# Block loads that wait for every row and pad, and root steps moved behind the slots

**Trace summary.** One profiled execution on the slowest core, in us unless ns is written; L12 is line 12 of the kernel. 1 busy time (PEld: TensorE's weight loads), 2 busy tenths in 40 slices (PEclk: granted clock), 3 DMA queues, 4 the chain that ended last, 5 costly groups with the idle time before them and its releaser, 6 DMA issues.

```text
span 806.5 us, 18251 instructions
## 1 busy us (share of the span) xinstructions
PE 701.5 (87%) x5240; PEld 562.0 (70%) x5240; DVE 560.2 (69%) x1661; ACT 512.8 (64%) x992; POOL 347.4 (43%) x638
## 2 busy tenths in 40 slices
PE   5686767661999999999999999999999999997665
PEld 4555656551888888888887887887888888884322
DVE  3659888863566544365778778778778778777884
ACT  4677566530435633555877877877877877875865
POOL 1332667777133322454544544534534535535310
PEclk9796555555999999999999999999999999999777
DMA  7646577233669773433344434444444435434233
GB/s 253 192 143 219 186 221 229 100 122 115 163 159 205 174 130 64 68 42 61 62 80 73 81 73 74 80 74 76 84 69 76 91 62 81 73 48 74 59 65 79
DMA packets 154574, 88.31 MB, mean 109 GB/s; under 512 B 104924, under 2 KB 149615, under 8 KB 154481
## 3 DMA queue, kind: packets, MB, share of 16 engines
q1 hardware_dynamic: 139889, 67.95, 34.3%
q0 software_dynamic: 14304, 18.92, 13.8%
q10 hardware_dynamic: 288, 0.27, 0.1%
HBM read 33.50 MB, written 31.32 MB: 80 GB/s over the span
## 4 chain that ended last, share of the span: by engine, by line
PE 67%; DVE 13%; POOL 5%; issue 5%; ACT 5%; DMA 4%; SPq 1%; ACTq 0%; DVEq 0%; POOLq 0%
PE ps L1493 65%; POOL sent L643 3%; PE ps L1496 2%; DMA sent<-rows,x_slot 2%; DVE stat L1067 2%; POOL x_rows L671 1%; DMA xa<-in_x 1%; DVE hm L1355 1%; ACT xn L725 1%; DVE xa L1116 1%; ACT w1h L716 1%; ACT pr L756 1%; DMA stage<-in_L_ffn_w 1%; DVE w1l L1131 1%; DVE nt L1093 1%
## 5 line engine op out<-in xcount | busy, mean ns | idle before, releaser
L671 POOL DMA_INDIRECT x_rows<-by,meta x78 | 125.8, 1613 | 281.0 <-ACT by L864 248.7
L1493 PE MATMUL ps<-bxT,w1h 128*128 128x256 f16 x1248 | 208.5, 274 | 7.9 <-issue 7.9
L1493 PE MATMUL ps<-bxT,w1l 128*128 128x256 f16 x624 | 171.0, 274 | 0.0
L1493 PE MATMUL ps<-w2h,hidh 128*128 x624 | 170.5, 273 | 0.0
L1493 PE MATMUL ps<-w2l,hidh 128*128 x624 | 170.1, 273 | 0.0
L1493 PE MATMUL ps<-w2h,hidl 128*128 x624 | 170.1, 273 | 0.0
L853 ACT ACTIVATE hid<-ps,bcols 128x256 f32<-128x256 f32 x312 | 127.4, 469 | 50.0 <-PE ps L1493 48.0
L1269 DVE CAST hidh<-hid 128x512 f16<-128x512 f32 x156 | 69.4, 445 | 104.5 <-ACT hid L853 55.6
L1493 PEld LDWEIGHTS ps<-bxT,w1h 128*128 x1248 | 121.2, 98 | 29.4 <-issue 8.0
L1271 DVE TENSOR_TENSOR hidl<-hid,hidh 128x512 f16<-128x512 f32 x156 | 108.0, 692 | 5.4
L643 POOL DMA_INDIRECT sent<-rows,x_slot x64 | 70.4, 1100 | 40.2 <-DVE x_slot L1177 21.4
(11 more groups left out here) (201 smaller groups left out, 1283.2 us busy)
## 6 DMA issues: line engine op xcount, KB each, us to landing
stage<-in_L_ffn_w SPq DMA_DIRECT2D x32, 512.0 KB, 5.6
xa<-in_x SPq DMA_DIRECT2D x8, 512.0 KB, 4.6
x_rows<-xa SPq DMA_DIRECT2D x8, 512.0 KB, 6.3
xe_all<-x_rows SPq DMA_DIRECT2D x16, 256.0 KB, 2.9
out<-xe_all SPq DMA_DIRECT2D x16, 256.0 KB, 2.4
sent<-zrow SPq DMA_DIRECT2D x9, 265.0 KB, 2.6
xe_all<-in_L_ffn_w_gate SPq DMA_DIRECT2D x4, 512.0 KB, 5.1
xe_all<-in_L_ffn_w_up SPq DMA_DIRECT2D x4, 512.0 KB, 5.0
```

Source lines behind the costliest of these rows:

```text
L671: g.indirect_dma_start(x1_rows, bass.IndirectOffsetOnAxis(tail_ids(meta[n % 2][:], U32)[:, h, :], 0), by[:, h, :], None, compute_op=ALU.ad ...
L1493: return nc.tensor.matmul(out_, lhsT, rhs, start=first, stop=last)
```

**Starting point.**

| what | value |
|---|---|
| time, median of 3 | 808.24 us |
| profiled execution: time / span | 808.26 us / 806.5 us |
| PE / DVE / ACT / POOL busy in the span | 701.5 / 560.2 / 512.8 / 347.4 us |
| PE busy in 180 to 200 us | 3.82 of 20 us, granted clock 0.50 |
| PE busy in 200 to 220 us | 18.65 of 20 us, granted clock 0.86 |
| PE busy in 400 to 700 us | 300.00 of 300 us, granted clock 1.00 |
| share of PE in the chain that ended last | 67% |
| indirect DMA `sent<-rows` on POOL | 64, 70.4 us busy, 1100 ns mean |

**Task.**

```python
x = x + xattn0(layernorm(x), ctx)            # L0 attention
# L0 ffn: mixture of 8 experts, two picked for each token
logits = xf @ w_router
probs = softmax(logits)
topk_w, topk_idx = top_k(probs, 2)
h = gelu(einsum('te,ieh->tih', xf, w1) + b1)
out = einsum('tih,ihe->tie', h, w2) + b2
x = x + sum(out * weights[..., None], axis=1)
x = x + xattn1(ctx, ctx, layernorm(x), ...)  # L1 attention
x = x + bitlinear_ffn(layernorm(x))          # ternary weights, 8-bit activations
```

**Modification.** The first block's load waits until all 64 row writes and all 9 pad writes have landed (`SENT` and `pads_sent`); before, it waited until three quarters of the row writes of each parity had landed, and the rest was waited for later. The 8 pad writes of the experts are issued as soon as their places are known, four from SyncE and four from ScalarE, and no longer inside blocks 0 to 3. In VectorE's program of the first stage, `rstds` stands behind `places`, `low_rows` and the two `low_half`, and no longer ahead of them.

```diff
--- before.py
+++ after.py
@@ -57,7 +57,6 @@
 PERIODS = PARTS + 4
 TILE0 = FIRST + 5
 SUMS, MEANS, QUANTS, TURNS = (0, 1, 2), 3, (3, 4, 5), 6
-PADS, WHOLE = (0, 1, 2, 3), 3 * PARTS // 4
 STEPS = TILE0 + TILES + 2
 TAIL = NBLK - TILE0 - 1
 LATE, LATE_DOWN = 14, 23
@@ -460,13 +459,16 @@
                         load_piece(4 * part_at(n, "weights") + q)
 
             sp.wait_ge(b2_saved, 32)
-            for s in range(2):
-                sp.wait_ge(rows_sent[s], SENT // PARTS * WHOLE)
+            pads(sp, range(0, E // 2))
             sp.wait_ge(tables, 1)
 
             def load_block(n):
 
                 row = sp.value_load(block_row[0:1, n:n + 1], min_val=0, max_val=VOID)
+                if n == 0:
+                    sp.wait_ge(pads_sent, 16 * E + 16)
+                    for s in range(2):
+                        sp.wait_ge(rows_sent[s], SENT)
                 sp.dma_start_transpose(out=bxT[n % ST][:].bitcast(U16), in_=sent[bass.ds(row, BLK), 0:2 * D])\
                   .then_inc(bx_in[n % ST], 16)
 
@@ -547,22 +549,14 @@
                 if n in QUANTS:
                     tern_out_piece(2 * QUANTS.index(n))
                     tern_out_piece(2 * QUANTS.index(n) + 1)
-                if n + 4 == 4 * WHOLE - 8:
-                    for s in range(2):
-                        sp.wait_ge(rows_sent[s], SENT)
-                    sp.wait_ge(pads_sent, 16 * E + 16)
                 if n + 4 < NBLK:
                     sp.wait_ge(hid_mm, PAIRS * (n + 3))
                     load_block(n + 4)
                 if unit_at(n, "turn_xq") is not None:
                     turned_integers(unit_at(n, "turn_xq"))
-                if n in PADS:
-                    pads(sp, range(2 * PADS.index(n), 2 * PADS.index(n) + 2))
                 if n == TURNS:
                     for s in range(2):
                         sp.wait_ge(tern_saved[s], 16 * 3)
-                        sp.wait_ge(rows_sent[s], SENT)
-                    sp.wait_ge(pads_sent, 16 * E + 16)
                     for w, turned in enumerate((wgT, wuT, wdT)):
                         sp.dma_start_transpose(out=turned[:], in_=tern_rows[w]).then_inc(tern_back, 16)
             load_x2(15)
@@ -841,6 +835,7 @@
                     high_half(4 * more + 3)
 
 
+            pads(act, range(E // 2, E))
             act.wait_ge(tables, 1)
 
             def gelu_pair(n, p, e):
@@ -1211,8 +1206,6 @@
                     stats1(part_at(n, "stats1"))
                 if part_at(n, "max1") is not None:
                     max1(part_at(n, "max1"))
-                if n:
-                    rstds(n)
                 if part_at(n, "places") is not None:
                     places(part_at(n, "places"))
                 if part_at(n, "low_rows") is not None:
@@ -1220,6 +1213,8 @@
                 if part_at(n, "halves") is not None:
                     low_half(4 * part_at(n, "halves"))
                     low_half(4 * part_at(n, "halves") + 1)
+                if n:
+                    rstds(n)
                 if part_at(n, "gate_max") is not None:
                     gate_max(part_at(n, "gate_max"))
                 if part_at(n, "picks") is not None:
```

**Predicted.** Where the blocks begin, the kernel was taken as bound by what lets TensorE start. 808.2 + 10.8 for the wait - 3 for the moved roots = 816 us, with 811.5 to 820 us eight times in ten.

**After the run.** Run time went up by 1.9%.

The changed kernel takes 824.18 us (median of 4 runs, 822.25 to 824.75) against 808.68 us beside it: ratio 1.0187, 95% interval 1.0167 to 1.0208, 15.5 us slower. Its profiled span is 822.8 us, 16.3 us above the 806.5 us of before.

The account below looks back on a forecast made before the run.

Parts of the forecast that it names:

- TensorE's start passes whole to the end: From the first expert product on, TensorE is busy without a gap, so a shift of its start reaches the end nearly whole.
- The wait costs 10.8 us: Start of blocks: block 0's load behind the last row's landing at 206.4 us starts TensorE at 212.1 us, 10.8 us late.
- The pads have landed before the last rows and cost nothing there: End of routing: the 2.1 MB of pads, written while the last rows are sent, should have landed before them.
- the pads' leaving blocks 0 to 3 gains nothing there: Blocks 0 to 3: taking the pads out gains nothing, since TensorE was never idle there.
- Moving the roots gains 2 to 4 us, since they stay in the same loop: Routing stage: slots and sends start earlier, once, not growing with the periods; 2 to 4 us, net about 3 us.
- the rival that the prediction named: Routing stage: earlier sends shorten each of five or six periods by 2 us; time about 806 us; faster given 5%.
- 1 to 2 us in the early periods only: Routing stage: the first norm, behind the moved roots, waits for the low halves too; may lose 1 to 2 us.

**Why the prediction was wrong.**

The forecast was 816 us (811.5 to 820), from 10.8 us lost by a load that waits for the last row, less 3 us gained by moving the roots; the measured time is 824.18 us, 15.5 us slower. The direction was right. The sum had 7.8 us of slowdown in it, and the gap of 7.7 us is made of 0.7 us for the wait and 7.0 us for the roots, which cost 4.0 us on top of the wait where 3 us were to be gained. That the sign of the whole came out as forecast is due to the size of the wait; the sign of the roots' part did not.

**The main cause** of the measured slowdown is the wait: the transposing load of block 0 now waits until the last row has landed. With the waits and early pads alone the kernel took 819.49 us against 807.99 us, 11.5 us more; with the wait for the rows alone it was 10.1 us. The second cause is the place of the roots (VectorE's steps from variance to 1/sqrt, which the layer norms on ScalarE wait for): with them moved alone it took 813.08 us, 5.1 us more.

**TensorE's start passes whole to the end: right.** From the first expert product to the end it is 605.4 us in the changed kernel and 605.2 us before.

**The wait costs 10.8 us: right in mechanism, 0.7 us too small.** It was put together from a last send at 203.15 us, a landing 3 us later and 5.6 us from load to product. With the wait for all rows alone it measured 10.1 us, with a landing of 2.73 us; with the pads written early as well, 11.5 us. The landing was what was off then: 5.21 us, 4.46 us in the changed kernel. With the waits and early pads alone, two smaller differences hid part of that: the last send began 0.9 us earlier than in the kernel before, and the product followed the load after 5.4 us. The 5.6 us were put down to the transposing load. The last thing that TensorE waited for was a small copy of the biases `b_rows`, issued behind that load; it doesn't read the sent rows, so it could stand ahead of the wait. No run tried that.

**The pads have landed before the last rows and cost nothing there: wrong.** They were counted as bytes that fit into the time. But they share the 16 DMA engines with the rows: from 196 to 206 us their busy share is 0.24 in the run that waits for the rows alone and 1.03 in the run that also writes the pads early, and the last row takes 2.73 us to landing in the one and 5.21 us in the other. With the wait for rows alone and the pads left in blocks 0 to 3 the kernel took 818.07 us, 1.4 us less than the 819.49 us with early pads. The Trainium skill, "DMA: Bandwidth & Descriptors", section "Queues, rings and completion order", says that each DMA engine takes its queues in turns, a packet at a time; by that rule a row's packets take turns with the pads' packets on each engine that has both, and the traces agree in so far as the last row took 5.21 us with the pads beside it and 2.73 us without. That the pads' leaving blocks 0 to 3 gains nothing there was right: from the first product to the end it is 604.7 and 605.4 us without pads there, 604.9 to 605.7 us with them.

**Moving the roots gains 2 to 4 us, since they stay in the same loop: wrong, and this is the step that failed.** The prediction followed one loop, of two periods: slots, sends, landing, cast, norm, attention, statistics, roots, slots; it spans two periods because a buffer of rows is used again two parts later. It held that the roots only change their place in it, so that the gain comes once. They leave it: behind the slots they run beside the sends and the landing. With the roots right behind the slots the mean period fell from 19.1 to 17.5 us, and the chain that ended last has no roots between statistics and slots, where the kernel before has 3.5 us of them in one pass (0.9 us of it a collision with GpSimd). So the rival that the prediction named, some 2 us less in each period, has its mechanism right. In the changed kernel this loop no longer sets the pace: the wait of the casts for sent rows fell from 25.8 to 4.5 us in all.

What does is a second loop, of one period: the prediction saw that the norm would wait for the low halves too, but gave this 1 to 2 us in the early periods only, and worked out no round of it. The loop is: norm, attention, statistics, roots, next norm. Before, it had slack. The norm began at 121.93 us, the roots of the next period ended at 138.9 us, and the norm that needed them began at 141.27 us, 2.3 us later, because ScalarE stood at the cast of rows to float16, which waits for earlier sends to land. The change puts the slots (0.7 us), the low rows and the two low halves (together 3.5 us, 139.44 to 142.93 us in the trace of before) into this loop. 4.2 us less 2.3 us of slack, and less the 1.1 us by which the first root step had been drawn out by GpSimd, makes about 0.8 us a period; a period was 19.15 us before, and a round of the changed kernel without a collision measured 20.06 us.

Two more losses come with it. VectorE now reaches one of its small additions just ahead of GpSimd's long operations and stands 4.91 us, which makes one period 22.8 us. And the last three parts, sent back to back, begin later, because the slots of the first of them come at 175.68 instead of 171.21 us; with them the last send goes from 203.15 to 207.50 us.

Two runs show that it is the low rows and halves in the loop, and not the move or the collisions. With the roots right behind the slots, ahead of low rows and halves, the kernel took 798.65 us, 9.3 us below the kernel before: that is the gain, in every period, without the price. With GpSimd's long operations cut out, the moved roots still cost 8.3 us (811.43 against 803.16 us). The long operations cost the kernel with the roots as before 4.6 us (807.78 to 803.16 us without them) and the one with moved roots only 1.4 us (5.1 us above the kernel before with them, 3.7 us without). How the 5.1 us divide between the longer round and the one collision was not separated further.

**What to carry to other kernels.**

When an operation moves down an engine's program, list everyone who waits for its result, and for each of those loops work out the time of one round and its slack. Here the slack was 2.3 us and 4.2 us were put in. Of two positions, with the low rows and two low halves between them, one gained 9.3 us and the other lost 5.1 us.

A wait that is put on the last of a series of writes prices whatever runs beside those writes: traffic whose cost wasn't seen in another stage costs its share of the DMA engines there. And what stands between a wait and the next engine's start is to be read to its last link: here it was a small copy behind the load, and not the load.

**What the runs showed of the hardware.**

A small VectorE operation on two tensors in SBUF (128x8 bf16, 0.16 us by itself) took 4.91 us beside two successive GpSimd operations that read two tensors in SBUF (4.23 us together). It is recorded as started 0.65 us ahead of the first of them, and ended with the second. The Trainium skill, "SBUF — State Buffer", section "Who interferes with whom", says that a VectorE instruction with two inputs in SBUF contends with a GpSimd instruction that reads SBUF, that the port pair they share is an exclusive lock, and that the order of issue decides who blocks. The traces agree that VectorE is blocked, not slowed in proportion. By its recorded start, though, VectorE was the first here and still stood, and through two operations, not one. In the kernel before the same thing took 0.9 to 2.6 us from the first root step in each of four periods, and it went away when GpSimd's operations were cut to 8 columns (0.16 us for that step, 0.29 us for the addition).

From the issue of the first transposing load to the first product it took 5.3 to 5.4 us in the three kernels that wait for the last row, and 5.6 us before, where rows were still being sent. With the roots moved and no such wait it was 6.1 us (issue at 200.37 us, product at 206.43 us), and the small copy of the biases took 2.2 us there, against 1.6 us in the three.
